# Moving transposed squares of attention probabilities and inputs through DRAM: four writes and one read, against one write and one read with interleaved bands

## The chip, the cores and the metric

The kernel runs on one core of one Trainium2 chip. The metric is the device time of one execution in microseconds; lower is better. The time given for a kernel is the median of several runs. PE is TensorE, DVE is VectorE, ACT is ScalarE, POOL is GpSimd and SP is SyncE, which here only issues DMAs.

## What is computed

The reference is one transformer layer on 16 batch rows of 1024 tokens with 256 features, in float32. Attention and a routed feed-forward part both read the normalised input, and their sum goes onto the residual:

```python
xn = _layernorm(x)                                   # (16, 1024, 256)
q, k, v = xn @ Wq, xn @ Wk, xn @ Wv
scores = q @ k.T / sqrt(256), causal
attn = softmax(scores) @ v
sel = top4(sigmoid(xn @ expert_sel.T)), normalised   # 16 experts
ffn = sum over chosen e of sel[e] * (relu(xn @ keys[e]) @ values[e])
out = x + attn + ffn
```

## The kernel before, in words

One batch row is one step of the outer loop, about 81 us long in the steady state. Within a row, eight query tiles of 128 queries go through attention, and the feed-forward part runs as 16 units (4 groups of 4). Every matrix product is made of three float32r matmuls, high times high, high times low and low times high; ACT makes the high part of an operand (a rounding copy, line 593) and DVE or POOL the low part (a subtraction).

The order of all work is written out by hand in the strings `FIRST`, `ROW` and `LAST`. Each engine walks the same list and takes its own pieces, in order, and semaphores hold it where it depends on another. So each engine, and SP's DMA queue, is first in, first out.

The pieces of one query tile i (0 to 7; it has G = i + 1 key tiles, 128 G keys) are:

- S: PE makes the scores in PSUM (lines 993 to 995), DVE masks the diagonal and takes the row maximum (896, 898).
- E: ACT takes the exponential from PSUM into the SBUF tile `prob` with the sum of the row (line 634). I: DVE inverts the sum (890). Z: ACT scales `prob` by it (641).
- TP: DVE transposes each 32 x 32 square of `prob` in place (line 845).
- PW: SP writes the squares to a scratch in DRAM (`prob_out`, `squares_out`, line 497). PR: SP reads them back so that keys lie on partitions (`prob_back`, `squares_back`, line 501). PR waits until the write has landed.
- PH and PL: ACT and DVE make the high and the low part of the turned tile (593, 849). A: PE multiplies them by v (1074 to 1076).

The exponential already sorts the keys into four bands of 32 as it writes: it reads the scores as "(g b k)" and writes "(b g) k", with b the band of 32 keys within a key tile g. The square transpose then leaves key number b, g, i on partition (a, i), where a is the band of queries. The write is cut into four DMAs, one for each band a of 32 partitions, since the DRAM side has the order b, i, a, m (m is the row of 32 G queries-and-tiles that belongs to one band); each row of a partition is cut into four runs of 128 G bytes. The read is one DMA, with 512 G bytes in one run for each partition.

The input rows 1 to 15 go the same way in two halves: TV transposes the squares of the normalised half row in `xp` (828), TW writes them with four DMAs (`input_out`), TR reads them back (`input_back`), TH and TL make the high and low parts (593, 835). The input arrives already in bands through the host's arrangement `xs` (line 1183), which `load_row` reads with one DMA from ACT's queue (705).

The gates of the routed part go to DRAM and come back spread over partitions. GW writes them (`write_gates`, line 473) and waits on SP for the landing (208). GS+0 to GS+3 of the next row each issue two broadcast reads (`spread_gates`, line 463). The end of a row is ordered ... `G+ H14 GW+ U15 GS+0 H15 GS+1 L14 PH6 TP7 PL6 Q+0 Q+1 PW7 D14 GS+2 L15 D15 R2 R0 R1 RS2 RS1 A6 GS+3 RS0`, and the next row begins `M+04 P01 S0 K0 P06 W0 E0 P02 U0 PR-7 H0`, with `PH-7`, `PL-7` and `A-7` a little later. So on SP's queue the order is GW, four issues of GS+0 and GS+1, PW7, four issues of GS+2 and GS+3, PR7. ACT's own DMA queue carries RS (stores of the result, 694), XR (loads of the residual, 701) and the input row. K (`seed`, line 669) is an ACT copy that PE waits for.

Of the kernel before, what the change touches and what calls it, by code (L numbers as in the profile page):

```python
# [19 lines left out]
P = 128  # L20
# [3 lines left out]
ACT = mybir.ActivationFunctionType  # L24
AX = mybir.AxisListType

NB, S, D = 16, 1024, 256
NE, ES, TOPK = 16, 64, 4
HID = NE * ES
DC = D // P  # L30
# [78 lines left out]
HALF = NT // 2  # L109
N_CHOICE = 9  # L110
GROUPS = 4
SQUARE = 32
BANDS = P // SQUARE
# [62 lines left out]
def job_done(*job):  # L176

    return RING_NUMBER[job] + 1
# [25 lines left out]
def wait_apart(engine, sem, value, passed):  # L204


    engine.wait_ge(sem, value)
    engine.sem_inc(passed, 1)


def key_split(i):


    ext = (i + 1) * P
    return (ext, 1) if ext <= 512 else (ext // 2, 2)


def build(nc, x, xs, wqt, wkt, wvs, keys, values, route, ident_dram, mask_dram, out):
    ctx = ExitStack()
    with ctx:  # L220
        def sb(name, shape, dt=F32):
            return ctx.enter_context(nc.sbuf_tensor(name, shape, dt))
# [4 lines left out]
        def sem(name):  # L227
            return ctx.enter_context(nc.semaphore(name))
# [15 lines left out]
        prob = sb("prob", [P, 2, S])  # L244
# [75 lines left out]
        def xp_half(h):  # L320

            return xp[:, 4 * h:4 * h + 4].rearrange("p t d -> p (t d)")
# [29 lines left out]
        def bank_of(job):  # L352
# [10 lines left out]
        square_dram = nc.dram_tensor("square_scratch", (4, P * S), F32,  # L363
                                     kind="Internal").ap()
# [24 lines left out]
        x_left = [sem(f"x_left{h}") for h in range(2)]  # L389
# [5 lines left out]
        p_left = [sem(f"p_left{b}") for b in range(2)]  # L395
# [39 lines left out]
        def one_row(view, n):  # L435
            return view[bass.ds(n, 1)].rearrange("b p t d -> p (b t) d")

        def scores_of(r, i):
            n, banks = key_split(i)
            first = BANKS["S", r, i][0]  # L440
            flat = ps[:, first:first + banks].rearrange("p b n -> p (b n)")
            start = (banks - 1) * (512 - n)
            return flat[:, start:start + n * banks]
# [3 lines left out]
        @block.sync  # L447
        def _(sp):
            def load_ahead(n, tiles, into):
                sp.dma_start(xp[:, tiles], one_row(rows, n)[:, tiles]).then_inc(into, 16)  # L450

            def load_residual(n, k):
                pair = slice(2 * k, 2 * k + 2)
                sp.dma_start(xres[:, pair], one_row(rows, n)[:, pair]).then_inc(xres_in[k], 16)

            def spread_gates(r, u):

                g, n = u // 4, u % 4
                tok = slice(HALF_OF[n] * TOK, (HALF_OF[n] + 1) * TOK)
                for half in range(2):  # L460
                    e = 2 * (g + (4 * (n // 2))) + half
                    src = gate_dram[r % 2][e:e + 1, tok]
                    sp.dma_start(gates[half * ES:(half + 1) * ES, n],  # L463
                                 src.to_broadcast([ES, TOK])).then_inc(gates_in[n], 16)

            def next_gates(r, u):

                sp.wait_ge(h_ready, NU * r + u - 3)
                spread_gates(r, u)

            def write_gates(r):
                sp.wait_ge(ring_free, job_done("G", r))
                sp.dma_start(gate_dram[r % 2].rearrange("e (t s) -> (e t) s", t=NT), gate_t[:]).then_inc(scratch_in, 16)
                wait_apart(sp, scratch_in, 16 * (r + 1), passed)

            early, late = slice(0, EARLY), slice(EARLY, NT)
            load_ahead(0, early, x_early)
            sp.dma_start(ident[:], ident_dram).then_inc(ident_in, 16)
            sp.dma_start(wqt_raw, wqt.rearrange("(c p) n -> p c n", p=P)).then_inc(wq_in, 16)
            sp.dma_start(wkt_raw, wkt.rearrange("(c p) n -> p c n", p=P)).then_inc(wq_in, 16)  # L480
            load_ahead(0, late, x_late)
            sp.dma_start(wvs_raw.rearrange("p (c n) -> p c n", c=DC),
                         wvs.rearrange("(c p) n -> p c n", p=P)).then_inc(wv_in, 16)
            sp.dma_start(mask[:], mask_dram).then_inc(const_in, 16)
            sp.dma_start(route_sb[:], route.to_broadcast([P, 1])).then_inc(const_in, 16)
            sp.dma_start(up_raw.rearrange("p (c n) -> p c n", c=DC),
                         keys.rearrange("(c p) n -> p c n", p=P)).then_inc(up_in, 16)
            for n in range(2):
                chunks = slice(n * HC // 2, (n + 1) * HC // 2)
                sp.dma_start(dn_raw[n].rearrange("p (c n) -> p c n", c=HC // 2),  # L490
                             values.rearrange("(c p) n -> p c n", p=P)[:, chunks]).then_inc(dn_in[n], 16)
            def squares_out(of, tiles, slot, into):

                there = square_dram[slot, 0:P * P * tiles].rearrange("(b i a m) -> a i b m", b=BANDS, i=SQUARE, a=BANDS)
                for a in range(BANDS):
                    band = slice(a * SQUARE, (a + 1) * SQUARE)
                    sp.dma_start(there[a], of[band].rearrange("i (b m) -> i b m", b=BANDS)).then_inc(into, 16)  # L497

            def squares_back(to, tiles, slot, into):

                sp.dma_start(to, square_dram[slot, 0:P * P * tiles].rearrange("(p m) -> p m", p=P)).then_inc(into, 16)

            def input_out(r, h):
                sp.wait_ge(x_squares, 2 * (r - 1) + h + 1)
                squares_out(xp_half(h), NT, 2 + h, x_left[h])

            def input_back(r, h):
                sp.wait_ge(x_left[h], 16 * BANDS * r)
                squares_back(xp_half(h), NT, 2 + h, x_back[h])

            def prob_out(r, i):
                sp.wait_ge(p_squares, NT * r + i + 1)
                squares_out(prob[:, i % 2, 0:(i + 1) * P], i + 1, i % 2, p_left[i % 2])

            def prob_back(r, i):
                sp.wait_ge(p_left[i % 2], 16 * BANDS * (HALF * r + i // 2 + 1))
                squares_back(prob[:, i % 2, 0:(i + 1) * P], i + 1, i % 2, p_back[i % 2])

            sp.wait_ge(experts_lo, 5)
            for k in range(NBLK):  # L520
                load_residual(0, k)
            write_gates(0)
            sp.wait_ge(w_lo, 2)
            sp.wait_ge(experts_lo, FACTORS)
            for u in range(4):
                spread_gates(0, u)
            for step in WORK:
                kind = step[0]
                if kind == "GW":
                    write_gates(step[1])  # L530
                elif kind == "GS":
                    next_gates(*step[1:])
                elif kind == "TW":
                    input_out(*step[1:])
                elif kind == "TR":
                    input_back(*step[1:])
                elif kind == "PW":
                    prob_out(*step[1:])
                elif kind == "PR":
                    prob_back(*step[1:])  # L540
            for k in range(NBLK):
                sp.wait_ge(stored[k], 16 * NB)
# [48 lines left out]
        def _(act):  # L591
# [34 lines left out]
            def exponential(r, i):  # L626
                n, banks = key_split(i)
                act.wait_ge(max_ready, NT * r + i + 1)
                if r == 0 and i == 0:
                    act.wait_ge(experts_lo, 2)  # L630
                if r or i > 1:
                    act.wait_ge(p_low, NT * r + i - 1)
                squares = lambda a, order: a.rearrange(f"p ({order} k) -> p g b k", b=BANDS, k=SQUARE)
                nc.scalar.activation(squares(prob[:, i % 2, 0:n * banks], "b g"), squares(scores_of(r, i), "g b"), ACT.Exp,  # L634
                                     bias=neg_max[:, i:i + 1],
                                     accum_out=row_sum[:, i:i + 1]).then_inc(exp_done, 1)

# [564 lines left out]
```

## Time and profile before

| | us |
|---|---|
| median of 3 runs | 1346.44 |
| lowest, highest | 1344.71, 1348.46 |
| the profiled execution, whole time | 1339.3 |
| the profiled execution, span from the first to the last instruction | 1337.3 |
| PE busy in the span | 1300.1 (97%) |
| DVE busy | 1162.6 (87%) |
| ACT busy | 701.5 (52%) |
| POOL busy | 237.3 (18%) |

The granted TensorE clock is 0.8 to 0.9 of full speed in the first two of 40 slices and full after that (mean 0.995). The busy shares are averages over the span. The start (to about 45 us) and the end have their own limits; the 15 row ends between them repeat one pattern. A chain of waits is read from its end backwards: each line is what released the next. The letter q behind an engine (SPq, ACTq) means its sequencer, which issues DMAs; a line "DMA a<-b" is the time from the issue to the landing.

### The profile page before, as it was taken

Reading aid. Unit: us, or ns where it says so; the run is one execution under the profiler, and the core shown is the slowest. Engines: PE = TensorE matmul, PEld = TensorE weight load, DVE = VectorE, ACT = ScalarE, POOL = GpSimd, SP = SyncE. Lnnn points to the kernel's source line nnn. Section 1 sums busy time; section 2 is a strip of 40 time slices with the busy share of each in tenths; the row PEclk is TensorE's granted clock in tenths of the full one; section 3 lists DMA queues with packets and bytes.
Section 4 is the critical chain, followed back from the end, with each engine's and each line's share of the span. In section 5 each row is a group of like instructions: output and inputs, shape, how many; then the busy total and the mean of one; then the engine's idle time right before and its main releaser. Section 6 shows DMA issues by size and latency. Waiting matters only on the chain.

```text
span 1337.3 us, 24636 instructions
## 1 busy us (share of the span) xinstructions
PE 1300.1 (97%) x8491; PEld 1196.1 (89%) x8491; DVE 1162.6 (87%) x2594; ACT 701.5 (52%) x1424; POOL 237.3 (18%) x179
## 2 busy tenths in 40 slices
PE   5799999999999999999999999999999999999998
PEld 4698998989989899998989989899898999989998
DVE  7898998989989898898989989899898988989765
ACT  4464554645546455554645645455464555546453
POOL 5311211111120121211112111111211211111011
PEclk8899999999999999999999999999999999999999
DMA  3465646556565666655566466664656666566545
GB/s 129 149 188 164 189 138 194 165 181 192 147 191 153 185 184 188 185 160 175 164 196 191 141 186 181 178 190 149 193 151 186 184 188 184 159 181 176 151 142 155
DMA packets 199676, 230.14 MB, mean 172 GB/s; under 512 B 48256, under 2 KB 148608, under 8 KB 199552
## 3 DMA queue, kind: packets, MB, share of 16 engines
q1 hardware_dynamic: 161744, 180.33, 46.7%
q10 hardware_dynamic: 37808, 48.24, 11.2%
q8 instruction: 68, 1.11, 0.4%
q14 instruction: 56, 0.46, 0.1%
HBM read 157.17 MB, written 71.30 MB: 171 GB/s over the span
## 4 chain that ended last, share of the span: by engine, by line
PE 77%; DMA 9%; SPq 6%; DVE 5%; ACT 1%; issue 1%; POOL 0%; ACTq 0%; DVEq 0%
PE ps_acc L1140 8%; PE ps_acc L1142 8%; PE ps_acc L1138 8%; PE ps L993 7%; PE ps L995 7%; PE ps L994 7%; PE ps L1117 7%; PE ps L1118 6%; PE ps L1119 6%; DMA prob<-square_scratch 5%; PE ps_acc L1074 4%; SPq L463 4%; PE ps_acc L1075 4%; PE ps_acc L1076 4%; SPq L497 2%; DMA gate_scratch<-plus_space 1%
## 5 line engine op out<-in xcount | busy, mean ns | idle before, releaser
L579 POOL TENSOR_TENSOR h_lo<-hid,h_hi 128x512 fp32r<-128x512 f32 x128 | 181.6, 1419 | 966.7 <-ACT h_hi L593 966.7
L1142 PE MATMUL ps_acc<-dn_hi,h_lo 128*128 128x256 f32 x1024 | 289.5, 283 | 0.0
L1140 PE MATMUL ps_acc<-dn_lo,h_hi 128*128 128x256 f32 x1024 | 289.4, 283 | 0.0
L1138 PE MATMUL ps_acc<-dn_hi,h_hi 128*128 128x256 f32 x1024 | 289.1, 282 | 0.2 <-DVE h_lo L875 0.2
L593 ACT ACTIVATE h_hi<-hid 128x512 fp32r<-128x512 f32 x256 | 160.6, 628 | 137.3 <-DVE hid L869 74.5
L1138 PEld LDWEIGHTS ps_acc<-dn_hi,h_hi 128*128 128x128 f32 x1024 | 195.2, 191 | 8.1 <-DVE h_lo L875 0.8
L1140 PEld LDWEIGHTS ps_acc<-dn_lo,h_hi 128*128 128x128 f32 x1024 | 195.5, 191 | 6.2
L1142 PEld LDWEIGHTS ps_acc<-dn_hi,h_lo 128*128 128x128 f32 x1024 | 195.5, 191 | 0.0
L1074 PE MATMUL ps_acc<-v_hi,pt_hi 128*128 128x256 f32 x576 | 163.8, 284 | 8.2 <-DVE pt_lo L849 8.2
L1076 PE MATMUL ps_acc<-v_hi,pt_lo 128*128 128x256 f32 x576 | 162.6, 282 | 0.0
L1075 PE MATMUL ps_acc<-v_lo,pt_hi 128*128 128x256 f32 x576 | 162.6, 282 | 0.0
L634 ACT ACTIVATE prob<-ps,neg_max 128x128 f32<-128x128 f32 (+7 forms) x128 | 94.6, 739 | 78.2 <-DVE neg_max L898 48.7
L993 PE MATMUL ps<-xt_hi,q_hi 128*128 128x512 f32 (+4 forms) x384 | 131.2, 342 | 0.0
L994 PE MATMUL ps<-xt_lo,q_hi 128*128 128x512 f32 (+4 forms) x384 | 131.1, 341 | 0.0
L995 PE MATMUL ps<-xt_hi,q_lo 128*128 128x512 f32 (+4 forms) x384 | 131.0, 341 | 0.0
L849 DVE TENSOR_TENSOR pt_lo<-prob,pt_hi 128x128 fp32r<-128x128 f32 (+7 forms) x128 | 99.1, 775 | 30.6 <-ACT pt_hi L593 28.4
L869 DVE SCALAR_TENSOR_TENSOR hid<-ps,gates 128x512 f32<-128x512 f32 x128 | 87.9, 686 | 42.5 <-PE ps L1119 41.9
L1074 PEld LDWEIGHTS ps_acc<-v_hi,pt_hi 128*128 128x128 f32 x576 | 109.7, 190 | 16.7 <-DVE pt_lo L849 13.6
L593 ACT ACTIVATE pt_hi<-prob 128x128 fp32r<-128x128 f32 (+7 forms) x128 | 87.1, 680 | 66.6 <-DMA prob<-square_scratch 44.9
L641 ACT ACTIVATE prob<-prob,row_inv 128x128 f32<-128x128 f32 (+7 forms) x128 | 99.0, 774 | 37.9 <-DVE row_inv L890 37.9
L845 DVE STREAM_TRANSPOSE prob<-prob 128x128 f32<-128x128 f32 (+7 forms) x128 | 99.0, 773 | 20.5 <-ACT prob L641 17.8
L869 DVE SCALAR_TENSOR_TENSOR hid<-hid,gates 128x512 f32<-128x512 f32 x128 | 115.6, 903 | 0.8 <-DMA gates<-gate_scratch 0.5
(125 smaller groups left out, 3101.9 us busy)
## 6 DMA issues: line engine op xcount, KB each, us to landing
gates<-gate_scratch SPq DMA_DIRECT2D x512, 128.0 KB, 3.4
out<-xres ACTq DMA_DIRECT2D x64, 256.0 KB, 4.2
xp<-in_xs ACTq DMA_DIRECT2D x15, 1024.0 KB, 4.8
square_scratch<-xp SPq DMA_DIRECT2D x120, 128.0 KB, 2.3
xp<-square_scratch SPq DMA_DIRECT2D x30, 512.0 KB, 5.3
xres<-in_x ACTq DMA_DIRECT2D x60, 256.0 KB, 3.2
square_scratch<-prob SPq DMA_DIRECT2D x64, 128.0 KB, 3.3
prob<-square_scratch SPq DMA_DIRECT2D x16, 512.0 KB, 5.5
```

Source lines behind the costliest of these rows:

```text
L579: nc.gpsimd.tensor_tensor(h_lo[:, 1], hid[:, 1], h_hi[:, 1].bitcast(F32), ALU.subtract).then_inc(h_low_odd, 1)
L593: return nc.scalar.activation(to, of, ACT.Copy)
L869: nc.vector.scalar_tensor_tensor(out=hid[:, u % 2], in0=(chain, sums, hid[:, 0], hid[:, 1])[n], scalar=0.0, in1=gates[:, n], op0=ALU.max, ...
L993: nc.tensor.matmul(out_ap, s_hi, m_hi, start=(m == 0), stop=False)
L994: nc.tensor.matmul(out_ap, s_hi, m_lo, start=False, stop=False)
L995: ins = nc.tensor.matmul(out_ap, s_lo, m_hi, start=False, stop=(m == n - 1))
L1074: nc.tensor.matmul(to, hi, v_h, start=opens and kt == 0, stop=False, skip_group_check=True)
L1075: nc.tensor.matmul(to, hi, v_l, start=False, stop=False, skip_group_check=True)
L1076: ins = nc.tensor.matmul(to, lo, v_h, start=False, stop=closes and kt == i, skip_group_check=True)
L1138: nc.tensor.matmul(to, hi, dn_hi[:, hc], start=opens and t == 0, stop=False, skip_group_check=True)
L1140: nc.tensor.matmul(to, hi, dn_lo[:, hc], start=False, stop=False, skip_group_check=True)
L1142: ins = nc.tensor.matmul(to, lo, dn_hi[:, hc], start=False, stop=closes, skip_group_check=True)
```

## The change

The keys of a key tile are spread over the four bands by their remainder instead of in blocks: band b holds the keys 4 k + b, k from 0 to 31, where it held 32 b + k. The same is done to the features of the input. The square transpose then leaves on partition (a, i), in band b, the key 4 i + b; that is what one partition of the turned tile holds for every a. So the write can be the plain copy of all 128 partitions, one run of 512 G bytes each, in one DMA, and the read picks for each partition four runs of 128 G bytes, one for each a, in one DMA too. The semaphore's count for a write falls from 64 to 16. The exponential reads the scores in PSUM in steps of four words and writes `prob` as before. The host lays `xs` out by the remainder; its shape and DMA stay. Everything behind the read finds the same data in the same places.

```diff
             def squares_out(of, tiles, slot, into):
 
-                there = square_dram[slot, 0:P * P * tiles].rearrange("(b i a m) -> a i b m", b=BANDS, i=SQUARE, a=BANDS)
-                for a in range(BANDS):
-                    band = slice(a * SQUARE, (a + 1) * SQUARE)
-                    sp.dma_start(there[a], of[band].rearrange("i (b m) -> i b m", b=BANDS)).then_inc(into, 16)
+                there = square_dram[slot, 0:P * P * tiles].rearrange("(p m) -> p m", p=P)
+                sp.dma_start(there, of).then_inc(into, 16)
 
             def squares_back(to, tiles, slot, into):
 
-                sp.dma_start(to, square_dram[slot, 0:P * P * tiles].rearrange("(p m) -> p m", p=P)).then_inc(into, 16)
+                there = square_dram[slot, 0:P * P * tiles].rearrange("(a p m) -> p a m", a=BANDS, p=P)
+                sp.dma_start(to.rearrange("p (a m) -> p a m", a=BANDS), there).then_inc(into, 16)
 
             def input_back(r, h):
-                sp.wait_ge(x_left[h], 16 * BANDS * r)
+                sp.wait_ge(x_left[h], 16 * r)
 
             def prob_back(r, i):
-                sp.wait_ge(p_left[i % 2], 16 * BANDS * (HALF * r + i // 2 + 1))
+                sp.wait_ge(p_left[i % 2], 16 * (HALF * r + i // 2 + 1))
 
-                squares = lambda a, order: a.rearrange(f"p ({order} k) -> p g b k", b=BANDS, k=SQUARE)
-                nc.scalar.activation(squares(prob[:, i % 2, 0:n * banks], "b g"), squares(scores_of(r, i), "g b"), ACT.Exp,
+                squares = lambda a, order: a.rearrange(f"p ({order}) -> p g b k", b=BANDS, k=SQUARE)
+                nc.scalar.activation(squares(prob[:, i % 2, 0:n * banks], "b g k"), squares(scores_of(r, i), "g k b"), ACT.Exp,
 
-        "xs": laid("L0_attn_x").reshape(NB, 2, HALF, P, DC, BANDS, SQUARE).transpose(0, 1, 3, 5, 2, 4, 6),
+        "xs": laid("L0_attn_x").reshape(NB, 2, HALF, P, DC, SQUARE, BANDS).transpose(0, 1, 3, 6, 2, 4, 5),
```

## Rows read from the trace of the kernel before

**Rows 1.** The page, busy time of each engine, share of the span and instructions.
```profile
PE 1300.1 (97%) x8491; PEld 1196.1 (89%) x8491; DVE 1162.6 (87%) x2594; ACT 701.5 (52%) x1424; POOL 237.3 (18%) x179
```

**Rows 2.** Waits of PE: us in total, times, longest us.
```profile
PE ps L1018 <- DVE xp L773: 10.4, 2, 9.5
PE ps_acc L1074 <- DVE pt_lo L849: 8.2, 11, 1.4
...
PE ps L1117 <- ACT ps L593: 3.2, 5, 1.4
```

**Rows 3.** Chain of waits around one row's end, 350 to 385 us: start, us, what.
```profile
359.44 2.46 DMA gate_scratch<-plus_space
...
364.40 0.58 SPq L497
...
366.54 1.08 SPq L463
...
370.48 5.89 DMA prob<-square_scratch
...
376.39 1.07 ACT pt_hi L593
...
377.49 1.24 DVE pt_lo L849
```

**Rows 4.** Chain of waits around another row's end, 270 to 299 us.
```profile
282.62 0.58 SPq L497
...
284.24 4.81 DMA square_scratch<-prob
```

**Rows 5.** PE's timeline at that row's end; idle time before in brackets.
```profile
297.12 0.39 PE L1074 MATMUL ps_acc<-v_hi,pt_hi 128*128 128x256 f32 x1 [1.33 <-DVE pt_lo L849]
```

**Rows 6.** Stretches of the row end of rows 3; the last two columns are DMA share and GB/s.
```profile
366.50:370.50 4.00, 3.36 (x21) 2.86 (x21) 2.69 (x12) 0.87 (x2) 1.01 (x1) 1.00 0.97 287
370.50:376.40 5.90, 5.90 (x36) 5.25 (x35) 4.99 (x11) 2.79 (x8) 0.00 (x0) 1.00 0.83 234
```

**Rows 7.** DMA queues from 367 to 369 us: packets, MB, share of 16 engines.
```profile
q1 hardware_dynamic: 249, 0.23, 50.7%
q10 hardware_dynamic: 322, 0.31, 48.3%
```

**Rows 8.** SP's timeline at the end of the last row.
```profile
1317.61 1.75 SPq L497 DMA_DIRECT2D square_scratch<-prob  x4
1321.13 0.34 SPq L501 DMA_DIRECT2D prob<-square_scratch  x1
```

**Rows 9.** That read alone, line 501 from 1320.5 to 1323 us.
```profile
DMA to landing us min/median/max: 3.5/3.5/3.5
```

**Rows 10.** DMA issues by line; ns min/median/max of the issue.
```profile
L497 SPq DMA_DIRECT2D square_scratch<-prob x512: 302/433/1635, 47.5 to 1318.9; - x171
...
L694 ACTq DMA_DIRECT2D out<-xres x64: 378/390/1752, 118.1 to 1334.6; - x64
```

**Rows 11.** ACT's timeline, 355 to 382 us: three stores issued.
```profile
365.70 2.72 ACTq L694 DMA_DIRECT2D out<-xres  x3
```

**Rows 12.** Waits of all engines: ACT for the turned input.
```profile
ACT xt_hi L593 <- DMA xp<-square_scratch: 0.9, 3, 0.4
```

**Rows 13.** ACT's groups by shape: the exponential at its widest.
```profile
L634 ACT ACTIVATE prob<-ps,neg_max 128x1024 f32<-128x1024 f32 x16 | 17.9, 1117 | 16.2 <-DVE neg_max L898 16.2
```

**Rows 14.** Two DVE lines on 128 elements: one writes in steps of eight words.
```profile
L931 DVE SCALAR_TENSOR_TENSOR logit_space<-plus_space,route_sb,gate_inv x16: 459/468/2010, 36.7 to 1250.1; 128x128 f32<-128x128 f32 x16
...
L849 DVE TENSOR_TENSOR pt_lo<-prob,pt_hi 128x128 fp32r<-128x128 f32 x16 | 4.7, 293 | 0.0
```

**Rows 15.** DVE's timeline, 359 to 363 us: the transpose TP7.
```profile
360.53 1.24 DVE L845 STREAM_TRANSPOSE prob<-prob 128x1024 f32<-128x1024 f32 x1
```

**Rows 16.** ACT's, then PE's timeline: an exponential and the next user of its bank.
```profile
486.08 0.79 ACT L634 ACTIVATE prob<-ps,neg_max 128x640 f32<-128x640 f32 x1
...
487.69 0.28 PE L993 MATMUL ps<-wv_hi,xt_hi 128*128 128x272 f32 x1
```

## The prediction, made before the change was run

> **What bounds the kernel now.** I read the busy shares first: PE is busy 97% of the span, DVE 87%, ACT 52% [rows 1]. PE has 8491 matmuls to issue and the change removes none, so what can be won is PE's idle time, 1337.3 - 1300.1 = 37.2 us. The waits of PE tell where that lies [rows 2]: 10.4 us are two waits of the first transposes, at the start, which the change doesn't touch. What repeats is line 1074, the first matmul of an attention product, which waits for the low part of the turned probabilities: 8.2 us in 11 times. PE's timeline shows these at the row ends, before the product of tile 7, the widest [rows 5]. Next comes line 1117 behind the seed copy on ACT, 3.2 us in 5 times.
>
> The chain of waits around a row end says what makes tile 7 late [rows 3]. The gates' write lands, SP issues four gate reads, then the four writes of tile 7 from 364.40, then four more gate reads from 366.54, and the read of tile 7 at 370.48. That read takes 5.89 us, then ACT needs 1.07 and DVE 1.24, and PE starts at once. So SP's queue and the DMA engines end last here, not an engine. In another row the read waits for the write's landing instead [rows 4]. The 16 DMA engines are 97% busy while the second four gate reads are issued and 83% during the read [rows 6].
>
> **The change, part by part.**
>
> Issues on SP. The four writes occupy SP from 364.40 to 366.54, 2.14 us [rows 3]. One write remains, at 0.58 us as the first of these four, so what is queued behind it on SP (GS+2, GS+3, the read of tile 7) comes some 1.5 us sooner. Could one larger issue cost as much as four? A store of 256 pieces is issued in 390 ns, a write of 128 pieces in 433 [rows 10], so the number of pieces doesn't set it, and I take nothing more for the read's 512 pieces. There may be a second gain: ACT's three stores in the same stretch take 2.72 us, 0.9 each where the median is 0.39 [rows 10, 11], and SP's four gate reads 3.94 us from 366.54 to 370.48 [rows 3]. The two queues hold each other up; with fewer issues this may ease, which I don't count.
>
> Landing of the write. The read of tile 7 cannot go before it. The trace has no write of 512 KB in one DMA. The near bound is the last row, where the four writes are issued and landed within 1321.13 - 1317.61 = 3.52 us [rows 8]; the far one is the read of the same bytes among other transfers, 5.89 us [rows 3]. In rows 4 the last of the four lands 4.81 us after its own issue at 284.24, which is 6.4 us after the first issue at 282.62. A single write has all its bytes queued at the first issue; it lands between 3.5 and 5.9 us after it, and I take 5.2, nearer to rows 4 because its surroundings are the same. So the read is issued 6.4 - 5.2 = 1.2 us earlier, and SP, which has won 1.5 us, is there in time.
>
> The read. Its bytes stay, its pieces go from 4 KB to 1 KB. Alone the read takes 3.5 us [rows 9], at row ends 5.9 us, so 2.4 us of it are other transfers. Issued earlier it finds the gates' data issued earlier too, which may shorten it by a part of these 2.4; smaller pieces may lengthen it (first rival). I take it unchanged, with a range from 1 us shorter to 1.5 us longer. The low part of tile 7 is then ready 1.2 us earlier.
>
> PE. Of the 11 waits of 8.2 us only two exceed 1.2 us, with 1.41 [rows 2] and 1.33 [rows 5]; they keep 0.2 and 0.1 us. That gives 8.2 - 0.3 = 7.9 us less. What is late next is PE itself, or the seeds of line 1117, whose 3.2 us [rows 2] I leave in place.
>
> The other tiles and the input. Their PW has three issues less as well, but PE does not wait for them: line 1074's 11 waits stand at 11 of the 16 row ends, of which rows 5 show one. For the input ACT waits 0.9 us in all [rows 12], so its 30 moves are hidden before and after, behind a row's worth of work; without that cover each would cost what its read took longer. The input's new layout on the host changes neither bytes nor runs of the load. The statistics see the same values in another order.
>
> The exponential. It reads PSUM in steps of four words; its widest form takes 1.117 us now [rows 13]. No row shows ACT reading in such steps. The near bound is no change. The far bound is a DVE line which writes SBUF in steps of eight words: 468 ns for 128 elements against 293 for a contiguous line [rows 14], or 1.4 ns an element more. That would make the widest form 1.117 + 1024 x 0.0014 = 2.5 us, and a row's 4608 columns 6.3 us longer on ACT, which has half of its time idle. At the row end the delay reaches SP's queue through I, Z and TP: TP7 ends at 361.77 [rows 15], the first write is issued at 364.40, so 2.6 us are covered, more than 1.4. PE's next user of an exponential's bank starts 487.69 - 486.87 = 0.82 us after it [rows 16]; 640 x 0.0014 = 0.9 us would use this up. I take no loss, as ACT reads another memory there and what follows has that cover, and keep 0.5 us a row, 8 us in all, for the range.
>
> The Trainium skill (PSUM — Partial Sum Buffer, Specifications; SBUF — State Buffer, the note on cachelines) speaks against this part: PSUM has lines of 8 bytes, and access that isn't contiguous is said to slow matmuls there; a step of 16 bytes takes a new line for every element. No row here shows ACT in that case, and the pages give no price for it. By that rule the far bound would hold and the 7.9 us would be given back.
>
> **The sum.** The profiled execution takes 1339.3 us, 2.0 more than its span, and the median of the runs is 1346.4; I take the difference of 7.1 us as the same for both kernels. 1339.3 - 7.9 = 1331.4 profiled, 1338.5 in the median.
>
> **The rivals.**
>
> First, slower: the smaller read pieces lose against ACT's stores. While both queues had 1 KB pieces, from 367 to 369 us, SP's queue got 51% of the engines and ACT's 48% [rows 7]. After the change the read of tile 7, moved forward into that stretch, has such pieces too and competes one to one, where now its 4 KB pieces would be served four for one. If the stores take 1.5 us of its time and the write lands after 5.9 us (0.5 us won), the low part comes up to 1.0 us later at each of 15 row ends; half of that, 0.5 us, costs 15 x 0.5 = 8 us: 1354. It decides where the read's landing grows by more than its issue moves forward. For it speaks the DMA share of 97% [rows 6]; against it that the write's pieces grow to 4 KB and gain there what the read loses. The Trainium skill (DMA: Bandwidth & Descriptors, Queues, rings and completion order) has an engine take turns between queues, a packet of several descriptors at a time; by that the pieces' size would matter less, and the read lose less.
>
> Second, same: the DMA engines set the row end, not SP. From 366.5 to 376.4 us they have little idle time, 17% of 5.9 us in the read's stretch and 3% of 4.0 us before it [rows 6], 1.1 us in all; if the transfers just close up by a third of this, the low part comes 0.3 to 0.4 us earlier, and 11 waits give back 11 x 0.35 = 3.9 us at most: 1343. That the single write lands as late as the last of four, so that the change does not do what it says, ends here too.
>
> Third, same: the exponential at its far bound costs 0.5 us a row through banks and blocked DVE work, 8 us, which cancels the gain: 1346.
>
> Fourth, more than forecast: the easing between the two queues takes the seeds' 3.2 us as well: 1335.
>
> **How the numbers follow.** The forecast has a chance of 0.42, the fourth case 0.15, the second 0.18, the third 0.11, the first 0.14. A measurement of this kernel can tell some 0.3%, 4 us. Faster by more than that: forecast, fourth case and a part of the second, 0.61. Within it: 0.24. Slower: the first, and a little of the third beyond its price, 0.15. The range goes from 1333, which takes the whole 11.4 us of rows 2 and 2 us of matmuls stretched beside them, up to 1351, inside the first rival, beyond which I leave some 0.1; below it 0.05.
>
> **What would show it.** In the changed kernel's trace line 497 should have 128 issues for the probabilities in place of 512 [rows 10], and SP's issue of tile 7 about 0.6 us instead of 2.1. From the first issue of the write to the issue of the read at a row end should be about 5 us (now 6.1 to 6.4). The read should still land in 5 to 6 us. PE's waits of line 1074 should fall from 8.2 us to about 0.3. If the exponential of 1024 keys is over 1.2 us, the step has a price. The prediction is wrong if the read takes longer by more than a microsecond, or if PE's waits at row ends stay and the DMA share there is near 1.

## The result: 1324.7 us after 1345.6, a ratio of 0.984

The changed kernel takes 1324.66 us in the median of four runs (1322.15 to 1326.73), the kernel before 1345.58 beside it. The ratio is 0.9844 with a 95% interval of 0.9823 to 0.9864: 20.9 us faster. The sign and the place were forecast; 1338.5 us and a lower end of 1333 were not low enough.

The profiled execution of the changed kernel spans 1321.4 us, 15.9 less than before. Its busy times stand against [rows 1], same columns.

```profile
PE 1293.8 (98%) x8491; PEld 1196.3 (91%) x8491; DVE 1162.8 (88%) x2594; ACT 700.0 (53%) x1424; POOL 234.7 (18%) x179
```

The other engines work nearly as long as before. PE has the same 8491 matmuls, yet is called busy 6.3 us less, and idle 27.6 us in place of 37.2. PE's waits against [rows 2] (us in total, times, longest):

```profile
PE ps L1017 <- DVE xp L772: 10.6, 2, 9.6
PE ps_acc L1032 <- DVE logit_space L930: 6.0, 1, 6.0
PE ps L992 <- DVE v_lo L790: 2.9, 1, 2.9
PE ps L1116 <- DVE hid L823: 1.7, 1, 1.7
PE ps L1116 <- DVE hid L868: 1.3, 1, 1.3
PE ps_acc L1073 <- DVE pt_lo L848: 0.2, 1, 0.2
```

What is left lies at the start, but for one wait of 1.3 us for `hid`. The product of tile 7 (line 1073, before 1074) waits once, for 0.2 us. The seeds' 3.2 us are gone too. The chain that ended last, by engine, before and in the changed kernel, now lies on PE almost wholly:

```profile
PE 77%; DMA 9%; SPq 6%; DVE 5%; ACT 1%; issue 1%; POOL 0%; ACTq 0%; DVEq 0%
```

```profile
PE 92%; DVE 4%; DMA 2%; SPq 1%; issue 1%; ACT 0%; POOL 0%; DVEq 0%
```

SP's timeline at one row end, against [rows 3] (start, us, what; x4 are four issues merged):

```profile
836.57 0.33 SPq L473 DMA_DIRECT2D gate_scratch<-plus_space  x1
838.20 2.37 SPq L463 DMA_DIRECT2D gates<-gate_scratch  x4
840.61 0.58 SPq L495 DMA_DIRECT2D square_scratch<-prob  x1
841.24 3.64 SPq L463 DMA_DIRECT2D gates<-gate_scratch  x4
844.96 1.14 SPq L500 DMA_DIRECT2D prob<-square_scratch  x1
```

From the write at 840.61 to the read at 844.96 are 4.35 us, where it was 6.08. Sizes and median times to landing of tile 7's moves, before and in the changed kernel:

```profile
square_scratch<-prob SPq DMA_DIRECT2D x64, 128.0 KB, 3.3
prob<-square_scratch SPq DMA_DIRECT2D x16, 512.0 KB, 5.5
```

```profile
square_scratch<-prob SPq DMA_DIRECT2D x16, 512.0 KB, 3.7
prob<-square_scratch SPq DMA_DIRECT2D x16, 512.0 KB, 6.1
```

One write of 512 KB lands 3.7 us after its issue; a quarter of it took 3.3. The read got slower. And the exponential of 1024 keys takes 1116 ns in steps of four words, against 1117 [rows 13]:

```profile
L633 ACT ACTIVATE prob<-ps,neg_max 128x1024 f32<-128x1024 f32 x16 | 17.9, 1116 | 16.2 <-DVE neg_max L897 16.2
```

### The profile page after: what moved, and what is told of

The parts are those of the page before. It is cut to its first block, busy times and chain, and to the rows that moved or that the text cites. A ratio compares the mean times of both kernels' runs of the same rounds, so it can differ in the third digit from the quotient of the medians.

```text
span 1321.4 us, 24162 instructions
## 1 busy us (share of the span) xinstructions
PE 1293.8 (98%) x8491; PEld 1196.3 (91%) x8491; DVE 1162.8 (88%) x2594; ACT 700.0 (53%) x1424; POOL 234.7 (18%) x179
## 2 busy tenths in 40 slices
DMA packets 192089, 230.09 MB, mean 174 GB/s; under 512 B 40672, under 2 KB 141024, under 8 KB 191968
## 4 chain that ended last, share of the span: by engine, by line
PE 92%; DVE 4%; DMA 2%; SPq 1%; issue 1%; ACT 0%; POOL 0%; DVEq 0%
PE ps L992 9%; PE ps L994 9%; PE ps L993 9%; PE ps_acc L1139 9%; PE ps_acc L1141 9%; PE ps_acc L1137 9%; PE ps L1116 8%; PE ps L1117 7%; PE ps L1118 7%; PE ps_acc L1073 5%; PE ps_acc L1075 5%; PE ps_acc L1074 5%; SPq L463 1%; DMA prob<-square_scratch 1%; DMA gates<-gate_scratch 1%
## 5 line engine op out<-in xcount | busy, mean ns | idle before, releaser
L592 ACT ACTIVATE kept<-ps 128x512 f32<-128x512 f32 x128 | 76.2, 595 | 75.1 <-PE ps L1118 74.4
```

Source lines behind the costliest of these rows:

```text
L592: return nc.scalar.activation(to, of, ACT.Copy)
```

## The experiments

Two theories were set against each other first. Theory A: the gain arises at the row ends, where SP's queue stands between the gates and the read of tile 7. Theory B: fewer issues and larger runs ease the queues all over the row. The next pair asked which part of the single write helps.

| kernel | us, median | ratio to before, 95% interval |
|---|---|---|
| before, again | 1345.5 | 1.0007 (0.9988 to 1.0026) |
| only tile 7 new | 1327.9 | 0.9871 (0.984 to 0.9902) |
| all but tile 7 new | 1341.3 | 0.9978 (0.9961 to 0.9995) |
| steps of four only | 1345.0 | 1.0003 (0.9986 to 1.0019) |
| input only new | 1344.6 | 0.9983 (0.9968 to 0.9998) |
| changed, four writes | 1344.7 | 0.9981 (0.9965 to 0.9998) |
| changed, short runs in the write | 1324.9 | 0.9847 (0.9822 to 0.9872) |
| changed, one idle issue | 1325.8 | 0.9854 (0.9834 to 0.9873) |
| changed, three idle issues | 1333.6 | 0.9913 (0.9892 to 0.9934) |
| changed, six idle issues | 1352.9 | 1.0056 (1.0036 to 1.0075) |

**The kernel before, a second trace.** No edit.

> The kernel before once more, for a second trace. Its profiled execution of 1339.3 us lay 6.3 us under the median of its runs (1345.6), and the changed kernel's by 1.2. Theory A (the row ends): an execution near the median shows the same kinds of waits, longer: PE's waits of lines 1074 and 1117 come to 16 to 20 us instead of 11.4, all after the start. Theory B (something outside the row ends, the start or the matmul rate): these waits stay near 11 us and the span grows elsewhere.

Measured: 1345.5 us in the median; this profiled execution took 1344.2 us and spans 1342.2, 4.9 more than the one that the prediction read. PE's waits in it (us in total, times, longest):

```profile
PE ps_acc L1074 <- DVE pt_lo L849: 11.0, 10, 2.3
PE ps L1018 <- DVE xp L773: 10.6, 2, 9.6
PE ps_acc L1033 <- DVE logit_space L931: 6.1, 1, 6.1
PE ps L993 <- DVE v_lo L791: 3.1, 1, 3.1
PE ps L1117 <- DVE hid L824: 1.7, 1, 1.7
PE ps L1117 <- ACT ps L593: 1.6, 2, 1.4
PE ps L1117 <- DVE hid L869: 1.3, 1, 1.3
```

Line 1074 waits 11.0 us in place of 8.2. With the seed's 1.6 that is 12.6 us, and 15.6 with line 1117's two waits for `hid`, under the 16 to 20 that theory A expected. So this run does not decide between the theories: of 4.9 us more in the span, 1.2 are found here against the first trace's 11.4 (line 1074 2.8 more, the seed 1.6 less) and another 1.3 in the start's wait of line 1033, 4.8 us there. Some of the delay is not in this list at all; that is taken up below.

**Only tile 7 the new way, and all but tile 7.** In these kernels a tile is moved either way, and the count of landed writes is summed accordingly:

```diff
-                squares_out(prob[:, i % 2, 0:(i + 1) * P], i + 1, i % 2, p_left[i % 2])
+                squares_out(prob[:, i % 2, 0:(i + 1) * P], i + 1, i % 2, p_left[i % 2], i in NEW_TILES)
```

with `NEW_TILES` as (7,) and the input as before, or as 0 to 6 with the input new.

> Only tile 7 moves the new way (one write, one read in 1 KB runs, its exponential in steps of four); tiles 0 to 6 and the input move as before, with four writes. The answer stays the reference's. Theory A (the gain of 20.9 us arises at the row ends, where SP's queue stands between the gates and the read of tile 7): 1325 to 1329 us, ratio 0.985 to 0.988. Theory B (the 474 issues less and the bigger write runs ease the queues all over the row): a seventh to a half of the gain, 1335 to 1342 us.

> The complement: tiles 0 to 6 and the input move the new way, tile 7 with four writes and one read of 4 KB runs as before. Theory A: no gain, 1342 to 1347 us, and PE's waits before tile 7's product stay. Theory B: 1328 to 1336 us.

Measured: 1327.9 us, 17.7 less than before, for tile 7 alone; 1341.3, 4.3 less, for all the rest (142 of the 158 moves). In the second, PE still waits for tile 7:

```profile
PE ps_acc L1092 <- DVE pt_lo L867: 8.9, 12, 1.5
```

In the first the same wait is 0.4 us, once. Theory A holds: 16 moves of 158 bring 17.7 of the 20.9 us. Theory A's "no gain" for the rest was a little off; 0.2% remain there.

The gate reads come earlier too, since they stand behind the write on SP's queue. They are not what is won: DVE, which needs the gates, waits for their landing once in each trace, 0.5 us before and 1.0 us in the changed kernel.

**The exponential's steps alone.** Before, with the reads in steps of four for all tiles and every move as before. The keys then lie in another order than the rows of v, so the product of attention is another one; the work is the same.

```diff
-                nc.scalar.activation(squares(prob[:, i % 2, 0:n * banks], "b g"), squares(scores_of(r, i), "g b"), ACT.Exp,
+                nc.scalar.activation(squares(prob[:, i % 2, 0:n * banks], "b g k"), squares(scores_of(r, i), "g k b"), ACT.Exp,
```

> The kernel before with only the exponential's reads in steps of four words for all tiles; all moves as before. The keys then lie in another order than v's rows, so the product of attention is not the reference's; the amount of work is the same. Both theories: 1344 to 1347 us, with the exponential of 1024 keys at 1.12 us as in the changed kernel's trace. The rival of the prediction (a price for steps in PSUM) expected up to 8 us more.

Measured: 1345.0 us, ratio 1.0003. The steps cost nothing that shows; the exponential of 1024 keys takes 1116 ns in this trace too.

**The input alone.** The new `xs`, one write and one read for the 30 moves of the input; `NEW_TILES` is empty.

> Only the input's moves are the new way (30 of 158 moves, and the host's arrangement); all tiles of the probabilities move as before. The answer stays the reference's. The kernel with everything but tile 7 new ran at 1341.3, 4.3 us under before. If the input's moves, which run beside other queues' work, give that gain: 1340 to 1343. If the other seven tiles do: 1344 to 1347.

Measured: 1344.6 us where before ran at 1347.3 beside it, ratio 0.9983. That is 2.7 us of gain, which overlaps with the 4.3 of all but tile 7 within the intervals. How the small rest divides between the input and the seven tiles stays open.

**Four writes with long runs.** The changed kernel with its write cut by bands of partitions, which brings back the issues and keeps the runs:

```diff
-                sp.dma_start(there, of).then_inc(into, 16)
+                for a in range(BANDS):
+                    band = slice(a * SQUARE, (a + 1) * SQUARE)
+                    sp.dma_start(there[band], of[band]).then_inc(into, 16)
```

> The changed kernel with each write cut into four DMAs again, of 32 partitions each, but with the changed kernel's long runs (512 G bytes), and its one read in short runs. Theory I (SP's occupied time decides: four issues take 2.1 us where one takes 0.6, and gate reads and the read of tile 7 stand behind them): the read of tile 7 is issued 5.5 to 6.4 us after the first write, as before the change, and the time goes back to 1336 to 1345 us. Theory II (the landing decides, through the longer runs and the fewer completions): 4.0 to 4.6 us, and 1325 to 1331.

Measured: 1344.7 us. Nearly the whole gain is gone. SP's timeline at a row end:

```profile
446.97 1.98 SPq L503 DMA_DIRECT2D square_scratch<-prob  x4
449.00 4.08 SPq L467 DMA_DIRECT2D gates<-gate_scratch  x4
453.22 0.50 SPq L511 DMA_DIRECT2D prob<-square_scratch  x1
```

From the first write to the read are 6.25 us again, as before the change. This run alone does not separate the two theories: the landing of the write has gone back as well, from 4.0 to 6.1 us after its first issue (means, in the table below).

**One write with short runs.** The changed kernel with a gap of 64 words after each run in the scratch, so that runs cannot join:

```diff
-                there = square_dram[slot, 0:P * P * tiles].rearrange("(p m) -> p m", p=P)
-                sp.dma_start(there, of).then_inc(into, 16)
+                runs = square_runs(tiles, slot).rearrange("(p b) m -> p b m", b=BANDS)
+                sp.dma_start(runs[:, :, 0:SQUARE * tiles], of.rearrange("p (b m) -> p b m", b=BANDS)).then_inc(into, 16)
```

> The changed kernel with one issue for each write, but with a gap of 64 words after each run in the DRAM scratch, so that the write has four short runs for each partition (128 G bytes, 1 KB at tile 7) as before the change; the read has the same runs as in the changed kernel. Theory I (occupied time of SP): 1323 to 1328 us, with 4.0 to 4.5 us from write to read. Theory II (run length): the write lands later, 5 to 6 us, and 1334 to 1343.

Measured: 1324.9 us, the changed kernel's time. The execution has 252,761 packets where the changed kernel has 192,089, 158 x 384 = 60,672 more, as it should. Tile 7's moves (KB, median us to landing):

```profile
square_scratch<-prob SPq DMA_DIRECT2D x16, 512.0 KB, 4.2
prob<-square_scratch SPq DMA_DIRECT2D x16, 512.0 KB, 5.6
```

The write lands 0.5 us later in the median. In the means of the table below the read is issued 0.4 us later and takes 0.4 us less, so its data come as early as in the changed kernel. The length of the write's runs, one half of theory II, does not decide. Its other half, fewer completions and an earlier landing, comes with fewer issues and is not excluded by this run.

**Idle issues.** The changed kernel with one, three or six small DMAs on SP behind the write of tile 7. They move 4 KB each, and nobody reads them:

```diff
+                if i == NT - 1:
+                    for n in range(3):
+                        sp.dma_start(spare_dram[r, n], ident[0:SQUARE, 0:SQUARE]).then_inc(spare_left, 16)
```

> The changed kernel with three more DMAs on SP just behind the write of tile 7 in each row: 32 partitions x 128 bytes each to a scratch that nobody reads. They bring back the issues but no bytes to speak of. Theory I: SP reaches the read of tile 7 about 1.3 us later; product 7 has 0.05 to 0.97 us of room in the changed kernel's trace, mostly 0.5, so 0.8 us a row and what it holds up on DVE, 1335 to 1341 us. Theory II: nothing, 1323 to 1328.

> The changed kernel with one idle DMA (32 partitions x 128 bytes, to a scratch that nobody reads) behind the write of tile 7 in each row. Three of them cost 9 us. If product 7 has about 0.5 us of room, as most rows of the changed kernel's trace have, one issue of some 0.6 us is nearly covered: 1324 to 1328 us. If there is no room and each issue has its own price: 1327.5 (a third of 9 us more than 1324.7).

> The same with six idle DMAs. If the time follows the delay of the read of tile 7 less its room, three more issues of 0.6 us each at 15 row ends cost 15 x 1.8 = 27 us over three idle issues: 1355 to 1362. If the cost stays what three issues showed, 3 us for each: 1343. If the read comes back as much sooner as it is issued later, because the other transfers have gone by then: 1334 to 1340.

Measured, for one, three and six: 1325.8, 1333.6 and 1352.9 us. SP's timeline with three:

```profile
443.76 0.58 SPq L497 DMA_DIRECT2D square_scratch<-prob  x1
444.38 1.83 SPq L517 DMA_DIRECT2D spare<-ident  x3
446.26 2.82 SPq L465 DMA_DIRECT2D gates<-gate_scratch  x4
449.12 0.59 SPq L502 DMA_DIRECT2D prob<-square_scratch  x1
```

Each idle issue holds SP for 0.6 us. One is nearly covered; three cost 9 us and six 28, more than the change had won. So the cost grows once some room is used up, between the 1343 of a fixed price for each issue and the 1355 of a price for each microsecond. As the landing of the write stays where it was, SP's queue alone is enough to take the gain away.

The next table has the means over the 15 row ends, in us, worked out from the issues and landings of tile 7 in each trace. "SP free" is the end of the issue in front of the read. The read is issued when both the write has landed and SP is free.

| kernel | first write to its last landing | first write to SP free | first write to the read's issue | the read, issue to landing | end of TP7 to the read's landing | us, median |
|---|---|---|---|---|---|---|
| changed | 4.0 | 4.1 | 4.3 | 6.2 | 12.4 | 1324.7 |
| changed, short runs | 4.4 | 4.5 | 4.7 | 5.8 | 12.5 | 1324.9 |
| only tile 7 new | 4.1 | 4.1 | 4.4 | 6.0 | 12.5 | 1327.9 |
| one idle issue | 4.2 | 4.8 | 4.9 | 5.7 | 12.7 | 1325.8 |
| three idle issues | 4.2 | 5.8 | 5.8 | 5.7 | 13.5 | 1333.6 |
| changed, four writes | 6.1 | 6.3 | 6.5 | 5.4 | 13.9 | 1344.7 |
| before (first trace) | 6.1 | 6.3 | 6.4 | 5.5 | 14.0 | 1345.6 |
| six idle issues | 4.1 | 7.2 | 7.2 | 5.3 | 14.5 | 1352.9 |

The change moved both to about the same time, from 6.1 and 6.3 us to 4.0 and 4.1. Either of them left where it was would have held the read back.

In the changed kernel product 7 starts 0.55 us in the median after its low part is ready, where it was 0.06 us before: this is its room. With one idle issue the read is issued 0.6 us later, takes 0.5 us less, and its data come 0.3 us later, within the room. I had put theory I for three issues at 1335 to 1341; it was 1333.6. SP reached the read 1.5 us later, not 1.3, but the read took 0.5 us less, and its data came 1.1 us later; less the room this is some 8 us over 15 row ends, as an estimate.

Against the changed kernel four writes lose 20 us (18 by the ratios) and three idle issues, with the same number of issues at the row end, lose 9. The landing accounts for little of the difference: with four writes SP is free for the read only at 6.3 us, after the landing in 10 of the 15 row ends. With three idle issues it is free at 5.8. The four gate reads behind take 4.0 us with four writes and 3.0 us with three idle issues; why was not tested. Tile 7's data come 0.4 us later, some 7 us over 15 row ends, and the other 142 moves, which are cut in four in this kernel too, can add up to 4.3 us, as the kernel with all but tile 7 new showed.

The last column but one orders the times, with one exception near its lower end. From 12.7 to 14.5 us the median grows by 27 us, some 15 us for each microsecond, and the profiled executions themselves, from which the other columns come, by 20 us (1329.0 to 1348.7), some 11 for each. So most of a microsecond of delay at each of the 15 row ends reaches the end, though the steps between are uneven. Below 12.7 hardly anything more is won in the medians. The other four kernels with four writes for tile 7 stand at 14.0 to 14.2 us and 1341.3 to 1345.5.

## Why the prediction was right, and where it was wrong

**Right: the place, the cause and the sign.** SP's queue at the row end, and the wait of line 1074, were what the change relieved: tile 7 alone gives 17.7 of 20.9 us, and the idle issues take the gain away again. One write is issued in 0.58 us as put. Steps of four in PSUM cost nothing, as taken; the third rival falls (1116 ns, ratio 1.0003). What the Trainium skill says of lines of 8 bytes (PSUM — Partial Sum Buffer, Specifications) does not carry over to this read of ACT: no run here shows a cost. The second rival, in which the DMA engines set the row end, falls with the idle issues, which add next to no bytes and yet cost up to 28 us. In the first trace of before SP is free after the write's landing in 11 of 15 row ends, so the queue ended last more often than the landing [rows 3], [rows 4].

**Mis-sized: the landing of the write.** I took 5.2 us between the bounds of 3.5 and 5.9, "nearer to rows 4 because its surroundings are the same". It is 4.0 in the mean. The nearer row was the last row's 3.5: the surroundings were the same, but what had held the last quarter back was its own place behind three other issues. Before, it is issued 1.8 us after the first and lands 4.3 us after its own issue in the mean, no sooner than the whole write does in one DMA. SP's gain was too small as well: it is free 2.2 us sooner (6.3 to 4.1), where I had 1.5, in part since the four gate reads take 3.5 us in the mean where they took 3.9. The read is then issued 2.1 us earlier (6.4 to 4.3), where I had 1.2.

**Mis-sized: the read.** Taken unchanged, it takes 0.7 us longer (5.5 to 6.2). The first rival had named its pieces of 1 KB as the reason. But with the same pieces and a later issue it takes 5.7 us (one and three idle issues) and 5.3 (six), no more than pieces of 4 KB took before. With four writes, where it is issued as late as before, it takes 5.4 us with pieces of 1 KB against 5.5 with pieces of 4 KB. So what lengthens it is mostly that it is issued sooner, into the other transfers, and the rival falls. That the pieces cost nothing at all is not shown. The two errors have opposite signs and partly cancel: together the operand comes 14.0 - 12.4 = 1.6 us earlier, for a forecast of 1.2.

**The step that failed: "PE. Of the 11 waits of 8.2 us ...".** It took the list of PE's waits for all that there was to win at the row ends, and left the seeds in place. It gave 7.9 us, and 20.9 were measured. Of the 13.0 us between them 5.0 come from which executions were profiled, as the two traces differ by 15.9 us only; the other 8.0 lie between the two traces. Three things were missing from it.

First, the execution that was read was a good one. It took 1339.3 us where the median is 1345.6, and I took the difference as "the same for both kernels". It was not: the changed kernel's profiled execution took 1323.4 us, 1.2 under its median. The second trace of before has 11.0 us in that line, and PE's first matmul of product 7 comes 11.9 us later in all, over the 15 row ends, than in the changed kernel, counted from the matmul in front of it.

Second, the work behind the wait is late too. DVE works in order. While it waits for ACT's high part of tile 7, the pieces behind it stand still; one of them is J0 (line 824), on which PE's first matmul after product 7 waits. DVE's timeline of before, first trace:

```profile
377.49 1.23 DVE L849 TENSOR_TENSOR pt_lo<-prob,pt_hi 128x1024 fp32r<-128x1024 f32 x1 [1.16 <-ACT pt_hi L593]
378.63 1.78 DVE L869 SCALAR_TENSOR_TENSOR hid<-hid,gates 128x512 f32<-128x512 f32 x1
380.33 0.29 DVE L896 TENSOR_TENSOR ps<-ps,mask 128x128 f32<-128x128 f32 x1
380.66 0.56 DVE L898 TENSOR_REDUCE neg_max<-ps 128x1 f32<-128x384 f32 x1
381.13 0.15 DVE L890 RECIPROCAL row_inv<-row_sum 128x1 f32<-128x1 f32 x1
381.20 0.67 DVE L824 TENSOR_TENSOR hid<-ps,kept 128x512 f32<-128x512 f32 x1
```

Product 7 itself hides most of this, and PE's timeline shows no idle time there, only a matmul that starts late and seems long:

```profile
381.63 0.28 PE L1076 MATMUL ps_acc<-v_hi,pt_lo 128*128 128x256 f32 x1
381.93 0.50 PE L1117 MATMUL ps<-xt_hi,up_hi 128*128 128x512 f32 x1
382.26 0.39 PE L1118 MATMUL ps<-xt_lo,up_hi 128*128 128x512 f32 x1
```

Matmuls of this shape come 0.12 us apart, and here 0.30 pass. The weight loads' waits show it better; those of before, then those of the changed kernel (us in total, times, longest):

```profile
PEld ps L1117 <- DVE hid L824: 4.4, 16, 0.9
```

```profile
PEld ps L1116 <- DVE hid L823: 2.3, 3, 1.9
```

At the row ends these waits are nearly gone: 1.9 of the 2.3 us left are one wait at the start.

Third, short waits hide in PE's busy time, whose ends are modelled: 8491 matmuls took 1300.1 us and now take 1293.8. So PE's idle time of 37.2 us was not all that could be won. The weight loads wait for the low part of the turned probabilities longer than the list of PE shows, before and then in the changed kernel:

```profile
PEld ps_acc L1074 <- DVE pt_lo L849: 13.6, 13, 1.8
```

```profile
PEld ps_acc L1073 <- DVE pt_lo L848: 1.2, 2, 0.7
```

That is 12.4 us less, where PE's own list has 8.0 less; what is measured at the starts of the matmuls lies between. Starts of the pieces in the two traces of 1337.3 and 1321.4 us, piece by piece, place the 15.9 us so: 9.5 before product 7, 3.0 behind it, 3.1 before the seeds' matmuls at the start of a row, the rest of both signs and none above 1.3. With the second trace of before (1342.2 us, so 20.8 in all) it is 11.9, 4.2 and 1.5.

**The seeds.** The fourth case gave them a chance: "the easing between the two queues". The waits of line 1117 behind ACT's copy are gone in the changed kernel, 3.2 us of the first trace, and the traces speak for that case. ACT issues its three stores [rows 11] ahead of the seed copy, in order. From the second to the fifteenth row end they take 2.76 us in the mean in the first trace and 2.33 in the changed kernel. In the first trace the copy starts 0.1 us behind the last store at 7 of these 14 row ends, so that the stores hold it up; in the changed kernel it starts 0.44 us behind it at the soonest. All traces with four writes for tile 7 have 2.6 to 2.8 us there, and seeds' waits of 1.1 to 3.2 us. Those with one write have 2.3 to 2.5 us, and no such wait in four of six (1.5 us with only tile 7 new, 2.0 with one idle issue). Why idle issues do not slow the stores as four writes do was not tested.

## What to carry to other kernels

Behind an instruction that issues a DMA stands everything else on its queue: where a chain passes through the queue, count the issues and the time that each takes, not only the bytes, and prefer one large write to four quarters; here that held even with short runs. A list of waits of a well-filled engine can fall short of what can be won there, because neighbours that work in order hand the delay on, and because short pauses are counted as busy time. Read the waits of the weight loads beside it; compare the starts of the same instruction in two traces, or delay the suspect by a known amount and see what it costs. Read more than one execution where the profiled one is not near the median.

## What the runs showed of the hardware that I had not expected

The runs' length in a DRAM write mattered little: 512 runs of 1 KB in one DMA landed in 4.2 us in the median, 128 runs of 4 KB in 3.7, among the same other transfers. An issue of 4 KB holds SP as long as one of 512 KB: 1.83 us for three, against 0.58 for one. A quarter of a write, issued last of four, landed no sooner after its own issue than the whole write in one DMA: 4.3 us against 4.0 in the mean. ACT's three stores took 2.76 us to issue beside four writes on SP and 2.33 beside one. And ACT reads PSUM in steps of 16 bytes as fast as in order: 1116 ns for 1024 words, against 1117.
